# Attention in a decoder layer: projection matmuls spread over the four head steps of a batch

### What is the reference?

```python
HQ, HKV, HD = (32, 8, 64)
G = HQ // HKV                     # four query heads share one key/value head
...
B, L, D = x.shape                 # 4, 512, 512
q = (x @ Wq.T).reshape(B, L, HQ, HD)
k = (x @ Wk.T).reshape(B, L, HKV, HD)
v = (x @ Wv.T).reshape(B, L, HKV, HD)
q = _rope(q)
k = _rope(k)
...
attn = jnp.einsum('bkgqd,bkld->bkgql', qh, kh) * SCALE
attn = jnp.where(causal[None, None, None], attn, -jnp.inf)
p = jax.nn.softmax(attn, axis=-1)
out = jnp.einsum('bkgql,bkld->bkgqd', p, vh)
out = out.reshape(B, HQ, L, HD).transpose(0, 2, 1, 3).reshape(B, L, HQ * HD)
return out @ Wo.T
```

### Which lines change?

- The twelve matmuls of each projection become two pieces in one PSUM accumulation. The first nine of k with v are issued in h = 3 already, one step ahead of the batch that they went into before, the other three in h = 0 of that batch; the first six of the first query pair behind P times v in h = 0, the rest in h = 1; the first three of the second query pair behind P times v in h = 1, the other nine in h = 2.
- v is transposed into a bank of the probability transposes at the start of h = 3, and the second unit of transposes waits for v's low part.
- Two of the four output projection tiles move from behind P times v to ahead of the transposes, and the fourth tile too; the one that first uses new rows of the output weights stays behind P times v.
- ACT takes the second query pair and v one step earlier (h = 3), DVE its low part as well. POOL waits, in two of the three steps with a weight part, for DVE's low query parts before it computes that weight part.
- The loops of PE, ACT, DVE, POOL and SP over groups are written out.

```diff
@@ -65,6 +65,9 @@
 W1_SLOTS = {(2, 1): 2, (2, 2): 0, (2, 3): 1}
 
 
+KV_FIRST, Q01_FIRST, Q23_FIRST = 9, 6, 3
+
+
 def wait(eng, sem, value):
 
     if isinstance(value, int) and value <= 0:
@@ -177,22 +180,22 @@
                 last = nc.tensor.transpose(bank[t % 4][:, c * P:(c + 1) * P], ln_out[:, t % 2, c * P:(c + 1) * P], ident[:, :])
             last.then_inc(s["lnt_done"], 1)
 
-        def pe_proj(pe, b, r):
-
-            first = True
-            for c in range(DC):
-                for sp, mp in PASSES:
-                    last = nc.tensor.matmul(PJ_BANK[:, :], w1[sp][:, c, r * P:(r + 1) * P], xn[mp][:, c, b * L:(b + 1) * L],
-                                            start=first, stop=(c == DC - 1 and (sp, mp) == PASSES[-1]))
-                    first = False
-            last.then_inc(s["proj_done"], 1)
-
-        def pe_vt(pe, m):
+        def pe_proj(pe, b, r, begin=0, end=3 * DC):
+
+            for n in range(begin, end):
+                c, (sp, mp) = n // 3, PASSES[n % 3]
+                last = nc.tensor.matmul(PJ_BANK[:, :], w1[sp][:, c, r * P:(r + 1) * P], xn[mp][:, c, b * L:(b + 1) * L],
+                                        start=(n == 0), stop=(n == 3 * DC - 1))
+            if end == 3 * DC:
+                last.then_inc(s["proj_done"], 1)
+
+        def pe_vt(pe, m, heads_before):
 
             pe.wait_ge(s["vt_done"], m + 1)
             settled(pe)
+            wait(pe, s["pt_lo_done"], heads_before and 3 * heads_before - 1)
             for j in range(QB):
-                last = nc.tensor.transpose(PJ_BANK[:, j * HD:(j + 1) * HD], v_t[:, j * P:(j + 1) * P], ident[HD:P, HD:P])
+                last = nc.tensor.transpose(T_BANK[1][:, j * HD:(j + 1) * HD], v_t[:, j * P:(j + 1) * P], ident[HD:P, HD:P])
             last.then_inc(s["v_tr"], 1)
 
         def pe_scores(pe, n, m, h, kb):
@@ -213,6 +216,8 @@
 
             if u == 0:
                 pe.wait_ge(s["pnorm_done"], 4 * n + 4)
+            if u == 1 and n % G == 2 and n < HEADS * GROUPS - G:
+                pe.wait_ge(s["v_lo_done"], n // G + 2)
             wait(pe, s["pt_lo_done"], 3 * n + (0, 0, 1)[u])
             for k, (j, i) in enumerate(UNITS[u]):
                 last = nc.tensor.transpose(T_BANK[u % 2][:, k * P:(k + 1) * P],
@@ -268,38 +273,50 @@
                 d_begun = not (isinstance(g, int) and g == 0 and d < 1)
                 d_last = not (isinstance(g, int) and g == 0 and db < 1)
                 d_before_last = not (isinstance(g, int) and g == 0 and db < 2)
+                batch_after = next_batch and not (isinstance(g, int) and g == GROUPS - 1 and b >= B - 2)
                 if d_begun:
                     pe_ptrans(pe, dn_ - 1, (r + d - 1) % 3, 2)
+                if h == 3 and next_batch:
+                    pe_vt(pe, m + 1, dn_)
                 if more:
                     pe_scores(pe, n + 1, m if h < G - 1 else m + 1, (h + 1) % G, (b + (h == G - 1)) % 2)
-                if h < 3 and b == 3 and next_batch:
-                    pe.wait_ge(s["w1_lo_done"], 3 * g + 4 + h)
                 if h == 0 and next_batch:
-                    pe.wait_ge(s["v_lo_done"], m + 1)
-                    pe_proj(pe, (b + 1) % B, 2)
+                    pe_proj(pe, (b + 1) % B, 2, KV_FIRST)
                 if h == 1 and next_batch:
-                    pe.wait_ge(s["rope_in"], 3 * m + 4)
-                    pe.wait_ge(s["vt_done"], m + 2)
-                    pe_proj(pe, (b + 1) % B, 0)
+                    pe_proj(pe, (b + 1) % B, 0, Q01_FIRST)
                 if h == 2 and next_batch:
-                    pe.wait_ge(s["rope_in"], 3 * m + 5)
-                    pe_proj(pe, (b + 1) % B, 1)
-                if h == 3 and next_batch:
+                    pe_proj(pe, (b + 1) % B, 1, Q23_FIRST)
+                if h == 3 and batch_after:
+                    if b == 2:
+                        pe.wait_ge(s["w1_lo_done"], 3 * g + 4)
                     pe.wait_ge(s["rope_in"], 3 * m + 6)
-                    pe_vt(pe, m + 1)
+                    pe_proj(pe, (b + 2) % B, 2, 0, KV_FIRST)
                 if dh == 3 and d_last:
                     pe_wo(pe, dm - 1, (db - 1) % 2, 2)
+                new_w2 = dh == 1 and db == 1
+                if dh in (1, 2) and d_last and not new_w2:
+                    pe_wo(pe, dm - 1, (db - 1) % 2, dh - 1)
+                if dh == 0 and d_before_last:
+                    pe_wo(pe, dm - 2, db % 2, 3)
                 if d_here:
                     pe_ptrans(pe, dn_, (r + d) % 3, 0)
                     pe_ptrans(pe, dn_, (r + d) % 3, 1)
                 if d_begun:
                     pe_pv(pe, dn_ - 1, dm if dh else dm - 1, (d + 1) % 2, (db if dh else db + 1) % 2)
-                if dh in (1, 2) and d_last:
-                    if dh == 1 and db == 1:
-                        pe.wait_ge(s["w2_lo_done"], 2 * g + 2)
-                    pe_wo(pe, dm - 1, (db - 1) % 2, dh - 1)
-                if dh == 0 and d_before_last:
-                    pe_wo(pe, dm - 2, db % 2, 3)
+                if new_w2:
+                    pe.wait_ge(s["w2_lo_done"], 2 * g + 2)
+                    pe_wo(pe, dm - 1, 0, 0)
+                if h == 0 and next_batch:
+                    if b == 3:
+                        pe.wait_ge(s["w1_lo_done"], 3 * g + 5)
+                    pe.wait_ge(s["rope_in"], 3 * m + 4)
+                    pe.wait_ge(s["vt_done"], m + 2)
+                    pe_proj(pe, (b + 1) % B, 0, 0, Q01_FIRST)
+                if h == 1 and next_batch:
+                    if b == 3:
+                        pe.wait_ge(s["w1_lo_done"], 3 * g + 6)
+                    pe.wait_ge(s["rope_in"], 3 * m + 5)
+                    pe_proj(pe, (b + 1) % B, 1, 0, Q23_FIRST)
 
 
         def act_split(dst, src, sem_):
@@ -333,7 +350,7 @@
         def act_v(act, m, vb):
             act.wait_ge(s["v_tr"], m + 1)
             wait(act, s["pv_done"], 4 * m - 4)
-            act_split(v_st[:, vb, :, 0:HD], PJ_BANK[:, 0:QB * HD].rearrange("p (j d) -> p j d", j=QB), s["v_hi_done"])
+            act_split(v_st[:, vb, :, 0:HD], T_BANK[1][:, 0:QB * HD].rearrange("p (j d) -> p j d", j=QB), s["v_hi_done"])
 
         def act_w1(act, g, r):
 
@@ -383,9 +400,9 @@
                 d_before_last = not (isinstance(g, int) and g == 0 and db < 2)
                 if d_begun:
                     act_pt(act, dn_ - 1, (d + 1) % 2, 2)
-                if h == 0 and begun and front:
-                    act_rope(act, m, 2, b % 2)
-                if h in (1, 2) and next_batch:
+                if h == 3 and next_batch:
+                    act_v(act, m + 1, (b + 1) % 2)
+                if h and next_batch:
                     act_rope(act, m + 1, h - 1, (b + 1) % 2)
                 if more:
                     act_exp(act, n + 1, (r + c + 1) % 3)
@@ -394,8 +411,6 @@
                 if d_here:
                     act_pt(act, dn_, d % 2, 0)
                     act_pt(act, dn_, d % 2, 1)
-                if h == 3 and next_batch:
-                    act_v(act, m + 1, (b + 1) % 2)
                 if d_begun:
                     act_opart(act, dn_ - 1)
                 if d_begun and dh % 2 == 0:
@@ -449,7 +464,7 @@
 
         def dve_v(dve, m, vb):
             dve.wait_ge(s["v_hi_done"], m + 1)
-            dve_lo(v_st[:, vb, :, HD:P], PJ_BANK[:, 0:QB * HD].rearrange("p (j d) -> p j d", j=QB), v_st[:, vb, :, 0:HD], s["v_lo_done"])
+            dve_lo(v_st[:, vb, :, HD:P], T_BANK[1][:, 0:QB * HD].rearrange("p (j d) -> p j d", j=QB), v_st[:, vb, :, 0:HD], s["v_lo_done"])
 
         def w1_lo(vec, eng, g, r):
 
@@ -504,14 +519,15 @@
                     dve_masked(dve, n + 1, (r + c + 1) % 3)
                 if d_begun:
                     dve_pt(dve, dn_ - 1, (d + 1) % 2, 2)
+                new_w2 = dh == 1 and db == 1
+                if new_w2:
+                    dve_w2(dve, g)
                 if d_begun and dh % 2 == 1 and not (isinstance(g, int) and g == 0 and d == 1):
                     dve_o(dve, HEADS // 2 * g + (d - 1) // 2 - 1, ((d - 1) // 2 - 1) % 4)
-                if h == 0 and begun and front:
-                    dve_q_lo(dve, m, 2, b % 2)
-                if h == 2 and next_batch:
-                    dve_q_lo(dve, m + 1, 1, (b + 1) % 2)
-                if dh == 1 and db == 1:
-                    dve_w2(dve, g)
+                if h == 3 and next_batch:
+                    dve_v(dve, m + 1, (b + 1) % 2)
+                if h >= 2 and next_batch:
+                    dve_q_lo(dve, m + 1, h - 1, (b + 1) % 2)
                 if h < 3 and next_batch:
                     dve_rope_in(dve, m + 1, h, (b + 1) % 2)
                 if more:
@@ -521,14 +537,14 @@
                     dve_pt(dve, dn_, d % 2, 1)
                 if dh == 3 and d_last:
                     dve_woacc(dve, dm - 1, (db - 1) % B, 2)
-                if h == 3 and next_batch:
-                    dve_v(dve, m + 1, (b + 1) % 2)
-                if d_begun:
```

(34 more changed lines are left out.)

### Where does the old version spend its time?

One profiled execution on the slowest core, in us unless ns is written; L12 is line 12 of the kernel. 1 busy time (PEld: TensorE's weight loads), 2 busy tenths in 40 slices (PEclk: granted clock), 3 DMA queues, 4 the chain that ended last, 5 costly groups with the idle time before them and its releaser, 6 DMA issues. The chain is left out here.

```text
span 1633.0 us, 31154 instructions
## 1 busy us (share of the span) xinstructions
PE 1489.3 (91%) x8952; PEld 1313.6 (80%) x8952; DVE 1374.6 (84%) x3583; ACT 1057.3 (65%) x2464; POOL 841.3 (52%) x1024
## 2 busy tenths in 40 slices
PE   5789999999999899999999999688699999999994
PEld 4678888888888778888878878578589999999993
DVE  7788898898898788889889889578689988998892
ACT  3677777777777677777777777343146666666661
POOL 7657657657657466656656755267312223222321
PEclk9799999999999999999999999966599999999997
DMA  4000000000000000000000000141458778877775
GB/s 175 1 14 20 2 14 21 1 14 21 1 14 20 3 14 20 1 15 21 1 15 1 1 1 1 32 146 74 142 146 243 234 228 221 225 228 218 198 178 135
DMA packets 62030, 124.95 MB, mean 77 GB/s; under 512 B 20942, under 2 KB 21070, under 8 KB 61792
## 3 DMA queue, kind: packets, MB, share of 16 engines
q1 hardware_dynamic: 51408, 102.24, 19.5%
q0 software_dynamic: 10304, 20.59, 6.5%
q10 hardware_dynamic: 144, 0.07, 0.0%
HBM read 106.08 MB, written 24.71 MB: 80 GB/s over the span
## 5 line engine op out<-in xcount | busy, mean ns | idle before, releaser
L313 ACT ACTIVATE probs<-probs,neg_max 128x512 f32<-128x512 f32 (+3 forms) x512 | 281.7, 552 | 46.4 <-DVE neg_max L422 44.1
L546 POOL TENSOR_SCALAR probs<-probs,row_inv 128x512 f32<-128x512 f32 (+3 forms) x512 | 263.8, 534 | 42.8 <-DVE row_inv L429 42.8
L537 POOL TENSOR_TENSOR rot<-rot,sin 128x512 f32<-128x512 f32 (+1 forms) x96 | 123.8, 1289 | 308.0 <-DVE rot L441 303.7
L218 PE MATMUL bank<-ident,probs 128*128 128x128 f32 x1280 | 186.0, 276 | 59.6 <-DVE pt_lo L410 50.0
L410 DVE TENSOR_TENSOR pt_lo<-bank,pt_hi 128x512 fp32r<-128x512 f32 (+1 forms) x384 | 216.2, 590 | 26.5 <-ACT pt_hi L306 26.4
L306 ACT ACTIVATE pt_hi<-bank 128x512 fp32r<-128x512 f32 (+1 forms) x384 | 186.2, 518 | 74.3 <-PE bank L218 66.2
L422 DVE CUSTOM_DVE_ANT_0 probs<-bank,causal 128x512 f32<-128x512 f32 (+3 forms) x512 | 219.6, 481 | 10.9 <-issue 3.6
L1266 POOL DMA_INDIRECT acc<-ctx_raw,idx x46 | 75.5, 1642 | 297.2 <-ACT ctx_raw L1420 283.0
L218 PEld LDWEIGHTS bank<-ident,probs 128*128 128x128 f32 x1280 | 151.1, 142 | 94.9 <-DVE pt_lo L410 54.7
L1347 PE MATMUL bank<-xt_hi,gu_hi 128*128 128x256 f32 x736 | 209.0, 284 | 3.5 <-issue 2.0
L1347 PE MATMUL bank<-xt_hi,gu_lo 128*128 128x256 f32 x736 | 207.2, 282 | 0.0
(11 more groups left out here) (204 smaller groups left out, 3915.0 us busy)
## 6 DMA issues: line engine op xcount, KB each, us to landing
gu_raw<-in_gate_up SPq DMA_DIRECT2D x92, 512.0 KB, 4.3
dn_raw<-in_down SPq DMA_DIRECT2D x92, 256.0 KB, 3.7
w_raw<-in_wqkv SPq DMA_DIRECT2D x8, 768.0 KB, 4.2
w_raw<-in_wo_rows SPq DMA_DIRECT2D x8, 512.0 KB, 3.5
h_rows<-ln_h SPq DMA_DIRECT2D x16, 256.0 KB, 2.0
acc<-x_res SPq DMA_DIRECT2D x4, 1024.0 KB, 5.0
x_res<-in_x SPq DMA_DIRECT2D x3, 1024.0 KB, 11.1
ctx_raw<-in_ctx SPq DMA_DIRECT2D x2, 512.0 KB, 6.9
```

Source lines behind the costliest of these rows:

```text
L218: last = nc.tensor.transpose(T_BANK[u % 2][:, k * P:(k + 1) * P], probs[:, hb, P_AT[i] + j * P:P_AT[i] + (j + 1) * P], ident[:, :])
L313: nc.scalar.activation(row, row, ACT.Exp, bias=neg_max[:, hb, i:i + 1], scale=-1.0, accum_out=row_sum[:, hb, i:i + 1]).then_inc(s["exp_don ...
L537: nc.gpsimd.tensor_tensor(rot[0:rows, :], rot[0:rows, :], sin[0:rows, :], ALU.mult).then_inc(s["rot_sin"], 1)
L546: nc.gpsimd.tensor_scalar(row, row, row_inv[:, hb, i:i + 1], 0.0, ALU.mult, ALU.add).then_inc(s["pnorm_done"], 1)
```

### How long did it take before?

| | us |
|---|---|
| median of 3 runs | 1630.09 (1629.74 to 1633.28) |
| time of the profiled execution | 1634.84 |
| its span | 1633.0 |
| PE busy | 1489.3 (91%) |
| DVE busy | 1374.6 (84%) |
| ACT busy | 1057.3 (65%) |
| POOL busy | 841.3 (52%) |

### Did it help?

Change in run time: -0.46%.

The changed kernel took 1623.2 us (median of 20 runs, 1618.82 to 1628.77) against 1630.93 us before: ratio 0.9954, interval 0.9941 to 0.9966. It is faster by 7.7 us, not by the 35 us of the forecast, and the time lies just above the range. One of the 20 runs before took 2125.23 us, far from the others (1627.11 to 1637.87), and does not move the median. The profiled execution has a span of 1619.9 us against 1633.0. Of these 13.1 us, 9.3 lie in attention (its last transposes of probabilities start at 1032.78 us, for 1042.07 before) and 3.8 behind it, in the stretch that the change leaves alone.

The account below looks back on a forecast made before the run. PE was taken to bound the head steps; of 50.1 us of its waits (43.0 for pt_lo, 7.1 for POOL's norm) about two thirds, 35 us, would go, giving 1595 us, range 1580 to 1622.

Parts of the forecast that it names:

- the hole: PE's idle place in h = 3, the step without a projection: PE waits 1.53 us there; nine matmuls (2.05 us) were to fill it.
- where the kernel was bound: Between 120 and 1056 us, nearly all of the head steps, PE bounds, busy 879.07 of 936.00 us.
- PE's waits in h = 3: PE's transposes there wait for DVE's pt_lo; such waits total 43.0 us in 44 waits, some 1.4 us a batch.
- two thirds of the idle time, 35 us: Head steps: of 50.1 us of PE's waits (43.0 for pt_lo, 7.1 for POOL's row norm), 35 us would go.
- much DVE work in h = 2: In the h = 2 step, DVE's remaining work was one reason to take only two thirds of 50.1 us as gone.
- an output projection that waits for o_lo: Moved ahead of the transposes, it may wait for DVE's o_lo; the other reason for taking only two thirds of 50.1 us.
- the forecast's bad case: Early output projection meets o_lo late by 1.5 us in two steps a batch: 93 us lost, near 1688 us; slower 0.12.
- the loop's branch: The branch goes with the change; the 2.61 us wait behind it, at 555.84 us, was already counted in the 43.0 us.
- the third that would stay: The part of PE's 50.1 us of waits in the head steps not taken as gone, beside the 35 us.

### Why was the prediction wrong: the hole was filled, and the moved output projections opened others?

**Right: where the kernel was bound, and that PE's waits in h = 3 would go.** PE sets the pace of the head steps, and h = 3, which had no projection, held it by 1.3 us or more in each batch (6.8 us for 5.44 us of work). Nine projection matmuls now stand there and the step is 7.12 us long with 7.11 us of work. PE's waits for DVE's low part of the transposes fell from 43.0 to 18.7 us. With the projections whole again, all else as changed, a group of four batches took 123.6 us for 121.6 without half clock, so the pieces were worth about 15 us; the kernel took 1626.8 us, only 3.6 us more, while its profile has two stretches of half clock (a granted clock near 0.5) between 100 and 970 us and the changed kernel's six.

**Wrong: that two thirds of the idle time, 35 us, would be gone.** This is the step that failed: the kernel got faster by 7.7 us. Beyond PE's work of 115.3 us, a group (four batches of one key/value head) lost 7.8 us before and 6.3 us after, a fifth less and not two thirds. The forecast named two things that might spoil it, much DVE work in h = 2 and an output projection that waits for o_lo (the low part of the attention output, made by DVE), and left 15 us for them together. The wait for o_lo came, 0.4 us in one step of a batch, where the forecast's bad case had 1.5 us in two. What the forecast left out is what an output projection behind P times v does: it is 1.36 us of PE's work that covers the time in which the transposed probabilities go round through ACT and DVE to the next transposes.

**The main cause of the small gain: the two output projections moved ahead of the transposes.** With these put back behind P times v (and DVE's additions of them behind its head sum), and the projections still in pieces, the kernel took 1597.9 us: 25 us less than the changed kernel. About 16 us of that are the head steps, 2.1 us in each group, and about 8 us the clock, with one stretch of half clock between 100 and 970 us in place of six. Against before it is 33 to 34 us, close to the 35 us forecast, but that the two agree is in part luck: the head steps without half clock give some 27 us (123.0 to 119.5 us a group), and the rest is the loop's branch and the clock, which were not in the sum. Three small waits make up what ordinary batches lose after the change, all too short to be seen well in PE's busy share:

- From the transposes of h = 3 to those of h = 0, a chain through ACT's high part, DVE's low part, addition, head sum, masking and low part takes 6.12 us; PE has 5.74 us of matmuls in it once the output projection of h = 3 has gone forward. 0.4 us is lost in each batch. With the projection back the same distance is 7.12 us, all of it work. This is 1.8 of the 2.1 us a group.
- In h = 2 the output projection comes 3.4 us behind the start of the scores, and o_lo some 3.6 us: DVE masks, takes a low part and only then makes o_lo. It loses about 0.4 us, and nothing with the projection put back.
- v's transposes now share a PSUM bank with the second unit of probability transposes, so they wait until its low part is read out. This costs another 0.4 us in h = 2 (0.50 us behind the two transposes of probabilities, where 0.14 would do). The moved output projection did not open it: with the projection put back it was 0.60 us. So h = 2 fell only from 8.25 to 8.04 us, with 7.49 us of work. That the shared bank is the reason is read from the wait that the trace names; no run gave v another bank.

So an ordinary batch took 30.0 to 30.2 us after the change, for 30.2 to 30.6 before, where 29.4 us was to be had with the same projection pieces.

**The largest single stall is the step in which new output weights come in.** There DVE has 1.28 us more in line, for the low part of the weights, ahead of the low parts of the transposes that PE waits for; the change moved it ahead of o_lo and of the query's low part as well. Before, h = 2 of that batch took 8.6 us, after the change 9.73 us, and with the two output projections put back 9.70 us, so it is not their doing. With DVE's low part of the weights cut to a few columns the kernel took 1606.9 us, 16 us less than the changed kernel: about half by the shorter step (8.73 us), half because TensorE's clock no longer fell behind it. Why the step grew by 1.1 us with the change is open: no run put the low part of the weights back behind o_lo, or gave v's transposes, which now end this step, another bank.

**The clock was not in the sum at all.** The changed kernel's profile has six stretches at the lower of the two clock levels (1.2 for 2.4 GHz) between 100 and 970 us, each right behind that stall, and each lengthened its batch by 1.5 us (31.5 for 29.95); before it had four, three in h = 3 steps and one at the loop's branch. Between 350.3 and 353.7 us the granted clock was 0.52, just behind a wait of 1.41 us and a few short transposes. The Trainium skill, "TensorE: Matmul & The Clock Gate", section "What's actually happening", says that the clock is gated by how busy the array has recently been, with two levels; the trace agrees, in that a stretch at 0.52 followed PE's stall, and none was left between 100 and 970 us when the stall was shortened. That the clock fell behind such a stall is shown; that it must is not, since with the output projections back the step was as long, 9.71 us, and only one of eight had a fall behind it.

**DVE's load in the ordinary h = 2 step, the reason given for the third that would stay, was not one.** With 1.3 us of DVE's subtractions cut out of every such step, the step stayed at 8.2 us (8.25 before the cut). What it loses is the two waits above. That kernel took 1602.3 us; in its head steps it was faster only by the batch with the new output weights (8.73 us for its h = 2) and by the clock, as the kernel without the weights' low part was.

**POOL's wait for DVE does what it is for, and the timing doesn't show it.** The change lets POOL compute a low part of the weights only when DVE's low query parts are done. Without that wait one DVE subtraction of 0.69 us took 1.66 us again and the step with it 9.23 instead of 8.30 us, once in each group. The kernel still took 1623.2 us, the time with the wait. In the profiles the clock offsets it, with two stretches of half clock between 100 and 970 us in place of six; that this is so in every run is not shown. The third of POOL's weight parts has no such wait; beside it o_lo took 1.08 us for 0.68, and the step was 7.70 us long for 7.52. The Trainium skill, "SBUF — State Buffer", section "SBUF: two separate sides", says that GpSimd and VectorE take a port pair by turns, each for a whole instruction, when VectorE reads two SBUF operands; the trace agrees: DVE's 1.66 us ends 0.54 us behind POOL's 1.72 us. Both took longer than alone (0.69 and 1.29 us).

**The loop's branch** cost one batch 5 us in the trace (35.9 for 30.8), but the kernel before with only its loops written out took 1628.7 us against 1630.3, a ratio whose interval includes 1 (0.9969 to 1.0008). The forecast asked nothing of it beyond the waits, and no more can be claimed.

### What carries over to other kernels?

Evening out an engine's work is only half of a schedule: list, for each operand that comes back to the engine, how long its way through the other engines takes and how much of the engine's own work lies on that way, and move a block of work forward only if what is left still covers it. Where an engine looks busy nearly all the time, as PE here (838.11 of 860.00 us), read distances between starts instead of idle time, since late starts hide in the overlap of the records. And look for the one odd step in each round, here the arrival of new weights: a stall of 2.2 us there was followed by 1.5 us more through the clock in six groups of eight.

### What did the runs show of the hardware?

- A stall of PE of about 2 us (1.41 us idle and some short transposes) was followed by 3.4 us at a granted clock of 0.52 in six groups of eight, in two of eight with POOL's wait taken out, and in one of eight with the output projections put back, at the same length of the step (9.70 to 9.73 us). At 1.5 us each that is up to 8 us between orders of nearly the same work. The Trainium skill, "TensorE: Matmul & The Clock Gate", section "What's actually happening", says that the same kernel shows different numbers of matmuls at the lower clock from run to run; with one profile of each kernel, no run here shows it.
- 128x512 projection matmuls go out every 0.228 us at full clock while their records are 0.39 us long, so a start that is 0.2 us late leaves no idle time in the profile; PE's busy time in the same 860 us grew by 2.8% where the head steps passed grew by 1.3%.
- A DVE subtraction with two SBUF operands that met a POOL subtraction took 1.66 us for 0.69 us, and POOL's took 1.72 us for 1.29 us.
